# Rope columns grouped by halves, and attention scores made four heads at a time

### What does this kernel compute?

```python
def rotate_half(t):                       # first attention, 64 wide heads
    t1, t2 = jnp.split(t, 2, axis=-1)
    return jnp.concatenate([-t2, t1], axis=-1)
...
bq = bq * jnp.cos(q_freqs) + rotate_half(bq) * jnp.sin(q_freqs)
bk = bk * jnp.cos(freqs) + rotate_half(bk) * jnp.sin(freqs)
sim = jnp.where(mask, mask_value, jnp.einsum('bhwid,bhwjd->bhwij', bq, bk))
...
# third attention, 16 wide heads
att = jnp.einsum('bhsd,bhtd->bhst', q, k) / jnp.sqrt(jnp.float32(d))
...
x = _layernorm(x + _L0_attn_ref(x, ...))              # attention "a", rotary, window of 128
x = _layernorm(x + _L0_xattn_ref(x, ctx_1024, ...))   # attention "x"
x = _layernorm(x + _L0_ffn_ref(x, ...))               # quantised product
x = _layernorm(x + _L1_attn_ref(x, ...))              # linear attention
x = _layernorm(x + _L1_xattn_ref(x, ctx_1024, ...))   # attention "y", masked
x = _layernorm(x + _L1_ffn_ref(x, ...))               # 8 experts, 32 tokens each
```

### What does the change do?

The columns of the first attention's query and key weights are put, on the host, in another order: four heads share 128 partitions, 32 rows each, with the first halves of their features in one product and the second halves in the next. The exchange of halves is then an exchange of two column blocks of one tile, read in reverse by "rot" instead of copied to other partitions: one copy of 128 rows stands for four of 32. ScalarE makes the negated sines once. The scores of the first attention are two products of 32 rows, added in PSUM, where they were one of 64 rows. The stage "f" replaces "s" on TensorE for the attentions a and y; it fills the banks of four heads together, each head on its own 32 rows. VectorE may have to wait until a slot of the ring has been transposed. The orders of all engines and the banks are new; only TensorE's are shown here.

```diff
 PE_ORDER = """
-load.x@0 qkv0.r0@1 qkv0.r1@2 qkv0.r2@3 qkv0.r3@4 qkv0.v0@5 s.a2@67 s.a3@01 qkv0.v3@2 qkv0.r4@3 s.a4@56 qkv0.r5@7 qkv0.v2@0 p.a2@14 s.a5@56 p.a3@31
-qkv0.v1@4 qkv0.r6@0 s.a6@56 o.a2@1 p.a4@37 s.a7@24 o.a3@5 p.a5@61 o.a4@0 p.a6@37 o.a5@2 qkv0.r7@4 p.a7@16 o.a6@5 load.c@0 tern@37 o.a7@2 ky.all@5
-s.a0@16 s.a1@40 kx.1@3 kx.0@7 kx.2@2 p.a0@51 p.a1@60 o.a0@4 o.a1@3 kx.3@7 out0.0@2 out0.1@1 tx.0@5 vx.0@0 qx.00@6 tx.1@4 qx.01@3 s.x0@72 qx.10@5
-s.x1@10 s.x2@64 vx.2@3 p.x0@27 vx.1@5 qx.11@0 p.x1@14 vx.3@6 s.x3@27 s.x4@53 o.x0@0 p.x2@14 s.x5@62 o.x1@7 p.x3@03 s.x6@51 o.x2@4 o.x3@7 p.x4@03
-s.x7@26 outx.0@4 p.x5@71 o.x4@5 p.x6@03 o.x5@2 tq.0@6 o.x6@4 quant.0@1 p.x7@75 vy.all@0 tf.0@3 o.x7@2 ffn.0@6 outx.1@4 t1.0@5 qkv1.0@7 tq.1@1 v1.0@0
-quant.1@3 tf.1@2 tlq.0@6 tlk.0@5 ffn.1@4 linkv.all@1 lin.0@0732 t1.1@5 qkv1.1@6 lout.0@4 v1.1@1 to.0@5 tp.0@0 tlk.1@2 tlq.1@3 out1.0@7 lin.1@4651
-ty.0@0 qy.0@2 lout.1@3 s.y0@70 to.1@1 s.y1@45 tp.1@6 s.y4@23 out1.1@0 p.y0@71 p.y1@64 ty.1@5 s.y5@23 qy.1@0 o.y0@1 o.y1@7 p.y4@46 s.y2@52 p.y5@30
-o.y4@1 s.y3@74 o.y5@6 s.y6@25 p.y2@10 outy.0@3 s.y7@47 p.y3@62 o.y2@5 p.y6@01 mx.0@3 o.y3@4 p.y7@72 mg.0.0@65 mg.0.1@43 o.y6@0 o.y7@1 mt.0.0@2
-mt.0.1@7 outy.1@5 md.0@6 mx.1@3 mg.1.0@42 mg.1.1@01 mt.1.0@7 mt.1.1@5 md.1@3
+load.x@1 qkv0.r0@1 qkv0.r1@0 qkv0.r2@2 qkv0.r3@3 f.a1@1756 qkv0.r4@4 qkv0.v3@0 qkv0.r5@5 qkv0.v2@1 f.a2@7620 load.c@1 qkv0.v0@3 p.a2@54 qkv0.v1@6
+p.a3@17 qkv0.r6@5 qkv0.r7@3 f.a3@6012 o.a2@5 kx.1@4 p.a4@70 o.a3@6 o.a4@7 tern@53 ky.all@1 p.a5@45 f.a0@3026 kx.2@7 p.a6@40 kx.0@1 kx.3@3 o.a5@5
+o.a6@0 p.a7@23 p.a0@56 o.a7@4 p.a1@03 o.a0@6 o.a1@4 vx.2@0 out0.0@5 out0.1@7 tx.0@3 vx.0@5 qx.00@6 vx.1@4 tx.1@3 s.x0@67 s.x1@45 qx.11@2 qx.01@1
+vx.3@7 p.x0@31 s.x7@24 s.x2@57 p.x1@10 qx.10@3 s.x3@24 o.x0@5 o.x1@0 p.x7@16 p.x2@72 s.x4@04 s.x6@13 o.x7@5 p.x3@60 o.x2@2 o.x3@7 s.x5@65 outx.0@1
+p.x4@72 p.x6@01 o.x4@2 tq.0@5 quant.0@5 p.x5@73 o.x6@2 o.x5@6 tf.0@0 ffn.0@5 outx.1@0 t1.0@1 qkv1.0@1 tq.1@6 quant.1@4 v1.0@0 tf.1@7 tlq.0@4 ffn.1@6
+tlk.0@1 lin.0@7635 t1.1@2 qkv1.1@1 lout.0@6 v1.1@3 to.0@6 linkv.all@2 tp.0@5 tlq.1@1 tlk.1@6 out1.0@7 vy.all@0 lin.1@6153 ty.0@2 qy.0@4 f.y2@4150
+lout.1@2 f.y0@3650 to.1@4 p.y5@23 p.y4@61 tp.1@4 out1.1@5 o.y5@4 o.y4@1 p.y0@40 p.y1@54 ty.1@1 o.y0@6 o.y1@3 qy.1@7 outy.0@5 f.y1@3074 f.y3@2471
+p.y3@65 mx.0@6 o.y3@2 mg.0.0@75 mg.0.1@43 p.y6@65 p.y7@26 o.y6@3 p.y2@20 mt.0.0@4 o.y7@6 o.y2@3 mt.0.1@2 outy.1@3 md.0@0 mx.1@7 mg.1.0@53 mg.1.1@70
+mt.1.0@4 mt.1.1@3 md.1@5
...
+def scored_at(pair):
+
+    att, k = pair
+    return POSITION["pe"][("s", pair) if att == "attx" else ("f", (att, k // 2))]
+
+
+REUSED_LATE = {}
+for pair in PAIR_RANK:
+    reused = pair_before(pair, P_SLOTS)
+    if pair[0] != "attx" and reused and POSITION["pe"][("p", reused)] > scored_at(pair):
+        REUSED_LATE[pair] = reused
...
+        mask0 = split(rope_mask, 0, 2, P)
+        rope_mask_in = rope_mask[:, 0:2 * P + 2 * N]
+        cos0 = rope_mask[:, 2 * P:2 * P + N]
+        sin0 = rope_mask[:, 2 * P + N:2 * P + 2 * N]
+        minus_sin0 = rope_mask[:, 2 * P + 2 * N:2 * P + 3 * N]
+        sines0 = split(rope_mask, 2 * P + N, 2, N)
...
-                        swapped = rope_t[k % 2][:, 1, :, :]
+                        copied = rope_t[k % 2][:, 1, :, :]
                         if k == 0:
-                            pool.wait_ge(rope_in, 16)
-                        pool.wait_ge(rope_swapped, k + 1)
-                        nc.gpsimd.tensor_tensor(swapped, swapped, rope0[:, 1:2, :].broadcast_to([P, 2, N]), ALU.mult).then_inc(rope_sin, 1)
+                            pool.wait_ge(minus_sin, 1)
+                        pool.wait_ge(rope_copied, k + 1)
+                        nc.gpsimd.tensor_tensor(copied, copied, sines0, ALU.mult).then_inc(rope_sin, 1)
...
+                        act.wait_ge(rope_in, 16)
+                        nc.scalar.activation(minus_sin0, sin0, ACT.Copy, scale=-1.0).then_inc(minus_sin, 1)
...
-                        for i in range(4):
-                            src, dst = slice(32 * i, 32 * i + 32), slice(32 * (i ^ 1), 32 * (i ^ 1) + 32)
-                            last = nc.scalar.activation(rope_t[k % 2][dst, 1, :, :], b[src, :].rearrange("p (m n) -> p m n", m=2), ACT.Copy)
-                        last.then_inc(rope_swapped, 1)
+                        nc.scalar.activation(rope_t[k % 2][:, 1, :, :], b[:, :].rearrange("p (m n) -> p m n", m=2), ACT.Copy).then_inc(rope_copied, 1)
...
-                        dve.wait_ge(rope_swapped, k + 1)
-                        nc.vector.tensor_tensor(rope_t[k % 2][:, 0, :, :], two(b), rope0[:, 0:1, :].broadcast_to([P, 2, N]), ALU.mult).then_inc(done, 1)
+                        dve.wait_ge(rope_copied, k + 1)
+                        nc.vector.tensor_tensor(rope_t[k % 2][:, 0, :, :], two(b), cos0[:, None, :].broadcast_to([P, 2, N]), ALU.mult).then_inc(done, 1)
...
-                        nc.vector.tensor_tensor(qkT[:, 2 * g:2 * g + 2, s, :], rope_t[k % 2][:, 0, :, :], rope_t[k % 2][:, 1, :, :], ALU.add).then_inc(rope_done, 1)
+                        nc.vector.tensor_tensor(qkT[:, 2 * g:2 * g + 2, s, :], rope_t[k % 2][:, 0, :, :], rope_t[k % 2][:, 1, ::-1, :], ALU.add).then_inc(rope_done, 1)
...
+                                if i == 0 and pair in REUSED_LATE:
+                                    for v in heads(REUSED_LATE[pair]):
+                                        filled(dve, REUSED_LATE[pair][0], ("PT", v))
...
-                        elif att == "att0":
-
-                            pe.wait_ge(rope_done, 2 * ROPE_GROUPS.index(k // 2) + 2)
-                            banks = claims(pe, [(att, ("S", u)) for u in heads(pair)])
-                            for qb in range(TT):
-                                keys = P * (qb + 1)
+                    if stage == "f":
+
+                        att, g = pair
+                        scored = [(att, ("S", 4 * g + i)) for i in range(4)]
+                        if att == "atty":
+                            kt, t = divmod(g, 2)
+                            for i, (b, done) in enumerate(claims(pe, scored, [("qy", str(t)), ("ky", "all")])):
+                                rows32 = slice(32 * i, 32 * i + 32)
+                                mm(b[:, :], xq[rows32, kt, tok(t)], km[rows32, kt, :, :], start=True, stop=True).then_inc(done, 1)
+                            continue
+                        pe.wait_ge(rope_done, 2 * ROPE_GROUPS.index(g) + 2)
+                        banks = claims(pe, scored)
+                        for qb in range(TT):
+                            keys = P * (qb + 1)
+                            for half in range(2):
                                 for i, (b, done) in enumerate(banks):
-                                    head = slice(DH * i, DH * i + DH)
-                                    last = mm(b[:, qb * N:qb * N + keys], qkT[head, k, 0, tok(qb)], qkT[head, k, 1, 0:keys], start=True, stop=True)
-                                    if qb == TT - 1:
+                                    head = slice(32 * i, 32 * i + 32)
+                                    last = mm(b[:, qb * N:qb * N + keys], qkT[head, 2 * g + half, 0, tok(qb)], qkT[head, 2 * g + half, 1, 0:keys],
+                                              start=(half == 0), stop=(half == 1))
+                                    if qb == TT - 1 and half == 1:
                                         last.then_inc(done, 1)
...
-                                mm(b[:, :], xq[rows32, kt, tok(t)], km[rows32, kt, :, :], start=True, stop=True).then_inc(done, 1)
...
-    rope0 = np.concatenate([np.tile(c0.T, (2, 1)), np.tile(s0.T, (2, 1))], 1)
+    rope0 = np.concatenate([np.tile(c0.T[0:DH // 2], (4, 1)), np.tile(s0.T[DH // 2:DH], (4, 1))], 1)
...
-        qk = w[:, :2 * IN0].reshape(D, 2, 4, 4 * DH)
-        return np.concatenate([qk.transpose(0, 2, 1, 3).reshape(D, 2 * IN0), w[:, 2 * IN0:]], 1)
+        qk = w[:, :2 * IN0].reshape(D, 2, 4, 4, 2, DH // 2)
+        return np.concatenate([qk.transpose(0, 2, 1, 4, 3, 5).reshape(D, 2 * IN0), w[:, 2 * IN0:]], 1)
```

More of the change, by code:

```diff
@@ L58 @@
+p.y3@65 mx.0@6 o.y3@2 mg.0.0@75 mg.0.1@43 p.y6@65 p.y7@26 o.y6@3 p.y2@20 mt.0.0@4 o.y7@6 o.y2@3 mt.0.1@2 outy.1@3 md.0@0 mx.1@7 mg.1.0@53 mg.1.1@70
+mt.1.0@4 mt.1.1@3 md.1@5
 """
 ACT_ORDER = """
-load.x qkv0.r0 qkv0.r1 qkv0.r2 qkv0.r3 qkv0.v0 tern s.a2 s.a3 qkv0.r4 s.a4 qkv0.r5 p.a2 qkv0.v2 p.a3 s.a5 qkv0.v3 qkv0.v1 qkv0.r6 s.a6 p.a4 p.a5 s.a7
-p.a6 qkv0.r7 p.a7 load.c s.a0 s.a1 kx.0 kx.2 p.a0 p.a1 tx.0 vx.0 qx.00 tx.1 s.x0 qx.10 s.x1 s.x2 p.x0 vx.2 p.x1 s.x3 s.x4 p.x2 p.x3 s.x5 s.x6 p.x4
-s.x7 p.x5 p.x6 tq.0 p.x7 vy.all tf.0 t1.0 tq.1 v1.0 elu.0 tf.1 tlk.0 t1.1 lout.0 elu.1 v1.1 tp.0 tlk.1 ty.0 qy.0 lout.1 s.y0 tp.1 s.y1 s.y4 p.y0 p.y1
@@ L63 @@
-ty.1 qy.1 s.y5 p.y4 p.y5 s.y2 s.y3 p.y2 s.y6 p.y3 s.y7 mx.0 p.y6 p.y7 mg.0.0 mg.0.1 mt.0.0 mt.0.1 mx.1 mg.1.0 mg.1.1 mt.1.0 mt.1.1
```

(45 more changed lines are left out.)

### What did one profiled run look like?

How to read it: one execution, slowest core, us unless ns; L and a number is a source line. 1 busy time by engine, 2 the same in 40 slices (tenths; PEclk the granted TensorE clock), 3 DMA queues, 4 the chain that set the end, 5 groups by cost and what they waited for, 6 DMA issues and landing times.

```text
span 214.6 us, 4054 instructions; the slowest of 8 cores (209.5 to 214.6 us)
## 1 busy us (share of the span) xinstructions
PE 186.6 (87%) x1432; PEld 129.1 (60%) x1432; DVE 118.5 (55%) x368; ACT 109.5 (51%) x301; POOL 55.3 (26%) x83
## 2 busy tenths in 40 slices
PE   6799979888999999999999985875976999997780
PEld 6586645566778887767888753453734656553330
DVE  0015999875742427768955468777094584451302
ACT  2179998976390036849863123050276899111110
POOL 4024994542040223606650110102002001011001
PEclk9999999999999999999999998799799999986866
DMA  5999998982840066009300039803079800058000
GB/s 95 283 341 214 279 244 282 321 204 85 263 145 3 0 177 227 5 0 287 119 0 3 0 96 267 309 15 123 3 215 304 292 0 3 0 150 276 7 3 24
DMA packets 16484, 30.40 MB, mean 142 GB/s; under 512 B 1104, under 2 KB 11600, under 8 KB 16464
## 3 DMA queue, kind: packets, MB, share of 16 engines
q1 hardware_dynamic: 16464, 30.13, 46.9%
HBM read 29.87 MB, written 0.26 MB: 140 GB/s over the span
## 4 chain that ended last, share of the span: by engine, by line
PE 60%; DVE 16%; ACT 6%; issue 6%; DMA 5%; POOL 3%; SPq 0%; POOLq 0%; ACTq 0%; DVEq 0%
PE bank L1039 27%; PE bank L1176 6%; PE bank L1318 6%; ACT t_area L667 4%; DVE p_area L888 4%; PE bank L1138 4%; PE bank L1199 4%; DMA w_area<-in_wqkv 3%; PE bank L1159 2%; DMA w_area<-in_w 2%; PE bank L1053 2%; PE bank L1337 2%; PE bank L1149 2%; PE bank L1205 2%; PE bank L1269 1%
## 5 line engine op out<-in xcount | busy, mean ns | idle before, releaser
L593 POOL TENSOR_SCALAR p_area<-p_area,rowinv 128x128 f32<-128x128 f32 (+1 forms) x32 | 25.2, 800 | 32.9 <-DVE rowinv L900 32.9
L622 POOL TENSOR_SCALAR var_e<-mv 128x1 f32<-128x1 f32 x12 | 2.6, 220 | 99.0 <-DVE mv L816 98.9
L716 ACT ACTIVATE pt_area<-bank 128x512 f32<-128x512 f32 (+1 forms) x48 | 24.0, 566 | 6.1 <-PE bank L1176 6.0
L1039 PE MATMUL bank<-xT,w_area 128*128 128x256 f32 (+1 forms) x128 | 25.5, 355 | 1.5 <-DMA w_area<-in_wqkv 1.5
L1176 PE MATMUL bank<-ident_s,p_area 128*128 128x128 f32 x176 | 24.0, 278 | 2.3 <-issue 2.0
L1039 PEld LDWEIGHTS bank<-xT,w_area 128*128 128x128 f32 x128 | 21.4, 206 | 6.7 <-issue 2.7
L1176 PEld LDWEIGHTS bank<-ident_s,p_area 128*128 128x128 f32 x176 | 19.3, 141 | 9.1 <-issue 7.2
L667 ACT ACTIVATE t_area<-bank 32x512 f32<-32x512 f32 x32 | 18.8, 588 | 7.3 <-PE bank L1039 6.9
L638 ACT ACTIVATE xT<-bank 128x256 f32<-128x256 f32 (+1 forms) x11 | 4.4, 402 | 35.2 <-PE bank L1053 31.0
L703 ACT ACTIVATE p_area<-bank,negmax 128x256 f32<-128x256 f32 x32 | 14.7, 485 | 6.8 <-DVE negmax L878 6.8
L888 DVE CUSTOM_DVE_ANT_0 p_area<-bank,mask 128x256 f32<-128x256 f32 x32 | 11.7, 421 | 10.0 <-PE bank L1159 10.0
(11 more groups left out here) (157 smaller groups left out, 356.3 us busy)
## 6 DMA issues: line engine op xcount, KB each, us to landing
w_area<-in_w SPq DMA_DIRECT2D x9, 704.0 KB, 6.5
w_area<-in_w SPq DMA_DIRECT2D x6, 640.0 KB, 8.6
lin_area<-in_w SPq DMA_DIRECT2D x5, 704.0 KB, 10.3
w_area<-in_wqkv SPq DMA_DIRECT2D x6, 512.0 KB, 9.8
qk_area<-in_w SPq DMA_DIRECT2D x2, 704.0 KB, 10.9
w_area<-in_wout SPq DMA_DIRECT2D x1, 1024.0 KB, 16.0
w_area<-in_wk SPq DMA_DIRECT2D x1, 1024.0 KB, 16.7
w_area<-in_wv SPq DMA_DIRECT2D x1, 1024.0 KB, 17.3
```

The lines of the kernel that those rows point to most:

```text
L593: last = nc.gpsimd.tensor_scalar(p_ring[:, p, i, 0, 0:keys], p_ring[:, p, i, 0, 0:keys], rowinv[:, c, i, 0:1], None, ALU.mult)
L716: nc.scalar.activation(pt[:, slot, i, 0:cols], b[:, 0:cols], ACT.Copy).then_inc(done, 1)
L1039: last = mm(out, lhsT, rhs, start=(i == 0), stop=(i == len(pairs) - 1))
```

### How long did it take before?

| | before |
|---|---|
| time, median of 3 runs | 216.18 us (215.19 to 217.74) |
| profiled execution, slowest core (core 0) | span 214.6 us (cores 209.5 to 214.6) |
| PE busy | 186.6 us, 87% |
| DVE busy | 118.5 us, 55% |
| ACT busy | 109.5 us, 51% |
| POOL busy | 55.3 us, 26% |
| chain that ended last | PE 60%, DVE 16%, ACT 6%, issue 6%, DMA 5%, POOL 3% |
| DMA | 30.40 MB, mean 142 GB/s |

### What was predicted before the run?

TensorE was taken to set the pace where the change acts; gains of 2.5 + 2.5 + 2 = 7 us off 216.2 gave 209.2 us, 8 times in 10 between 204.5 and 214.

### Did it help?

Faster: a run takes 3.4% less time than it did.

The kernel takes 209.21 us (median of 4 runs, 207.87 to 210.12) where the one before takes 216.96 us (median of 4, 215.19 to 218.01): ratio 0.9659, 95% interval 0.9587 to 0.9732, 7.75 us less.

The account below looks back on a forecast made before the run.

Parts of the forecast that it names:

- The first attention's share: First attention: removing 24 ScalarE copies, 14 us, lets TensorE recover 2.5 us of its idle 3.4 us.
- VectorE becomes the next limit: First attention: with the copies gone, VectorE, busy 13.8 of 15 us, limits next, so 2.5 us is taken.
- The third attention: Third attention's scores: four heads at once take two heads' 1.06 us, saving TensorE 4.2 us; 2.5 us counted.
- The experts moved forward: First expert products ahead of three pairs' transposes and outputs: attention work covers part of a 5.13 us load, 2 us.
- The way to the slower side: Both attentions: four-bank claims and three slots make TensorE wait for VectorE, 1 us at eight groups, 217.5 us; slower 0.06.

### Why the total was forecast well, and three of its steps were not

The forecast was 209.2 us, 7 us off the 216.2 us known then; measured were 209.21 us, 7.75 us off 216.96. The steps fared less well than the sum. That it came so close is in part luck: one term has the wrong mechanism, and gains and losses of several us that were not forecast cancel.

**The main cause** is the work taken off ScalarE in the first attention. Eight copies of 128 rows, 595 ns each, stand for 32 copies of 32 rows at 588 ns. With the four copies put back into the changed kernel it took 214.4 us (median of four executions), so they are 5.2 of the 7.75 us (the kernel before took 217 us in both series of timings). With the third attention's scores doubled as well it took 216.7 us, so the work saved on these is 2.3 us, and the two together are nearly all of the gain. With the copies put back TensorE waited 3.1 us for a bank that ScalarE was to empty and 1.8 us for rotated columns, waits that the changed kernel has not. Part of the 5.2 us came by TensorE's clock: behind the 3.1 us wait it fell on five of eight cores, and 32 products took 2.94 us at a granted clock of 0.50 where they took 1.59 us at 1.00. VectorE: DVE Perf Modes, a page of the Trainium skill, gives in its section on the TRN2 errata a cost of a ScalarE instruction from PSUM that counts elements per row and not rows, 172 cycles and one for each element, at 1.2 GHz; for 512 elements that is an estimate of 570 ns. The trace agrees within 5%, with 588 ns for 32 rows and 595 ns for 128.

**The first attention's share** was put at 2.5 us, with the 3.4 us for which TensorE was idle as its bound. The first layer norm did come 3.0 us earlier. But the step counted the removed copies alone and gave the new orders no part in it, and that was wrong. In the kernel before, one copy for four brought that layer norm only 1.4 us forward (and 214.3 us in its one undisturbed execution), as TensorE, in its old order, still waited 2.1 us ahead of transposes and 1.4 us for VectorE. The new orders with the four copies brought nothing there: on the three cores that kept their clock its median is 71.3 us, as before the change. Only together do they make 3.0 us.

**"VectorE becomes the next limit"** failed. From 8 to 66 us the changed kernel's TensorE waits for nothing but weights (2.1 and 1.4 us on the profiled core), and it is busy 15.5 of 15.5 us from 14.5 to 30. VectorE is as full as before (12.9 of 15.5 us there, 12.4 before) and yet does not hold TensorE up.

**The third attention** was put at 2.5 us, less than the 4.2 us of TensorE's work that it should save. That held: four heads at once take 1.14 us, two took 1.13, and with each product computed twice, 3.8 us of work given back, the stage took 2.6 us longer. In time it was 216.7 against 214.4 us when the copies were back as well; the single undisturbed execution with the products doubled alone took 209.6 us, which does not show it. TensorE: Matmul & The Clock Gate, a page of the Trainium skill, says in its part on packing small matmuls that products whose operands start on different groups of 32 partitions run concurrently. The trace agrees: twice the products, 8 instructions for 4, in the same 1.1 us.

**The experts moved forward** were put at 2 us, for a load of 5.13 us covered by attention work. The mechanism was wrong. That load stood in the chain, but TensorE waited for no load there in either kernel: before, it landed at 192.76 us, when TensorE had been busy until 192.72. The second expert products waited 0.6 to 1.2 us for ScalarE's copy of the transposed tokens. What the early products cover is TensorE's wait for ScalarE, the exponentials of the last three pairs above all: put back to their old place they left it idle for 2.3 us and cost 3.7 us of the stage, read on one core. A load in the chain said here that it landed last, not that its reader was held up by it.

**Not forecast at all** were the orders elsewhere. Between the first attention and the linear one they win 2.5 us, the same in the changed kernel with the copies put back and with copies and doubled scores put back. In the linear attention 1.9 us are lost again, to TensorE's clock and not to work (below). With copies and doubled scores both put back, so that orders and banks alone were left, the kernel took 216.7 us, ratio 1.0016 (0.9967 to 1.0064): the orders' gains and losses cancel. The way to the slower side, four banks and three slots making TensorE wait for VectorE at each group of four heads, showed at one group of the third attention, 1.8 us, and at none of the first.

### What carries over to other kernels?

A layout that turns four narrow instructions into one wide one gave its full worth here only with orders made anew for it: the copies alone won 1.4 us up to the first layer norm, the new orders with the old copies nothing, and both together 3.0. To know what a step in a re-ordered kernel is worth, put back its cost alone (the narrow copies, the product twice), leave the orders as they are, and look at the granted clock before the difference is read as work; and before a load in the chain is counted as a wait, look whether the waits of its reader name it.

### What did the hardware show that was not expected?

In the linear attention seven of eight cores of the changed kernel lose 1.6 to 2.9 us to TensorE's clock. Windows on cores 2 and 4 (the last three figures are the granted clock, DMA share and GB/s), and the same four products of 512 columns on each in PE's timeline, core 2 first:

```profile
130.00:134.00 4.00, 3.03 (x5) 1.46 (x6) 2.75 (x5) 0.66 (x2) 0.00 (x0) 0.50 0.29 113
```

```profile
131.66 3.75 PE L1061 MATMUL bank<-wqkv,xT 128*128 128x512 f32 x4 [0.56 <-ACT xT L658]
```

```profile
130.00:134.00 4.00, 3.57 (x39) 2.11 (x40) 3.31 (x7) 1.10 (x3) 0.00 (x0) 1.00 0.07 27
```

```profile
130.43 1.96 PE L1061 MATMUL bank<-wqkv,xT 128*128 128x512 f32 x4 [0.56 <-ACT xT L658]
```

At a granted clock of 0.50, the lower level of 1.2 GHz, these products take 3.75 us, at 1.00, 2.4 GHz, they take 1.96. On core 2 short waits of TensorE for VectorE (0.97, 0.73 us) stood ahead of them; core 4 had waits of 0.97 and 1.67 us and kept its clock, and is the fastest of all, 199.7 us. From the quantised product's tile 1 to the linear attention's tile 0 core 4 takes 11.6 us, the others 13.2 to 14.5; before, six of eight cores took 11.6. The kernel before paid elsewhere: on its core 0 the second expert products ran at a reduced clock (0.55 from 194 to 198 us) and took 7.28 us in the chain, on the profiled core after 4.97 (1.00). So part of the 8.5 us between the two slowest profiled cores is where the clock fell; the milestones' median over eight cores differs by 6.5 us at the last layer norm. The first attention showed the same when the four copies were put back into the changed kernel: every core had the same wait of 3.1 us, five of them lost clock behind it, and three kept 1.00.
